# Where the low halves of the attention probabilities are computed: all 64 on VectorE instead of 37 there and 27 on GpSimd

**Trace summary.** The page is one execution under the profiler, slowest core; times in us unless marked ns, Lnnn a source line. Parts: engine busy times, 40 slices in busy tenths (PEclk is TensorE's granted clock), DMA queues, the critical chain, the costliest instruction groups (busy, mean ns, idle before and its releaser), DMA issues.

```text
span 290.2 us, 5999 instructions
## 1 busy us (share of the span) xinstructions
PE 238.3 (82%) x2240; PEld 218.8 (75%) x2240; DVE 193.9 (67%) x389; ACT 151.6 (52%) x297; POOL 146.8 (51%) x207
## 2 busy tenths in 40 slices
PE   7552657786877789989998999899899899798990
PEld 7442536676775779979997999899798798797980
DVE  2453355659969879666896999699888475551605
ACT  4233245547545467666755576656546555345430
POOL 4716557465557758917683867558466223020000
PEclk9966595577879899999999999999999999999997
DMA  6933873161143134105212510341001001010111
GB/s 211 294 100 102 301 207 91 49 165 49 38 128 94 40 90 132 38 21 147 56 40 62 141 56 4 93 129 38 2 2 40 2 2 37 1 38 0 38 36 36
DMA packets 23949, 22.87 MB, mean 79 GB/s; under 512 B 2928, under 2 KB 23664, under 8 KB 23920
## 3 DMA queue, kind: packets, MB, share of 16 engines
q1 hardware_dynamic: 23104, 22.29, 26.1%
q10 hardware_dynamic: 816, 0.20, 0.3%
HBM read 7.60 MB, written 2.10 MB: 33 GB/s over the span
## 4 chain that ended last, share of the span: by engine, by line
PE 69%; DVE 18%; issue 4%; POOL 4%; ACT 2%; DMA 2%; DVEq 0%; POOLq 0%; ACTq 0%
PE p_y L807 19%; PE p_mm L742 6%; PE p_g L742 5%; PE p_mm L744 5%; PE p_mm L743 5%; PE p_s L876 5%; PE p_g L743 5%; PE p_g L744 5%; DVE row_max L642 4%; DVE qk_rest L672 4%; PE p_st L771 3%; PE p_t L751 3%; PE p_o L901 2%; PE p_o L903 2%; PE p_t L845 1%
## 5 line engine op out<-in xcount | busy, mean ns | idle before, releaser
L642 DVE TENSOR_REDUCE row_max<-p_s 128x4 f32<-128x512 f32 x64 | 43.8, 684 | 39.3 <-PE p_s L876 39.2
L807 PE MATMUL p_y<-w_proj_raw,h_act 128*128 128x256 f32 x256 | 61.3, 383 | 0.0
L807 PEld LDWEIGHTS p_y<-w_proj_raw,h_act 128*128 128x128 f32 x256 | 46.3, 190 | 5.1
L456 ACT ACTIVATE prob<-p_st 128x512 f32<-128x512 f32 x64 | 38.0, 593 | 13.4 <-PE p_st L771 11.2
L742 PE MATMUL p_g<-x_hi,w_fc_hi 128*128 128x256 f32 x128 | 39.3, 307 | 1.4 <-DVE x_lo L697 1.4
L876 PE MATMUL p_s<-K,Q 96*128 96x128 bf16 x256 | 28.3, 239 | 14.6 <-DVE row_max L642 8.6
L377 POOL TENSOR_TENSOR prob<-prob 128x512 f16<-128x512 f32 x27 | 32.8, 1218 | 10.0 <-ACT prob L456 10.0
L743 PE MATMUL p_g<-x_lo,w_fc_hi 128*128 128x256 f32 x128 | 36.1, 282 | 0.0
L744 PE MATMUL p_g<-x_hi,w_fc_lo 128*128 128x256 f32 x128 | 36.1, 282 | 0.0
L703 DVE TENSOR_TENSOR prob<-prob 128x512 f16<-128x512 f32 x37 | 36.0, 972 | 0.0
L876 PEld LDWEIGHTS p_s<-K,Q 96*128 96x128 bf16 x256 | 17.7, 106 | 19.7 <-DVE row_max L642 8.8
(11 more groups left out here) (95 smaller groups left out, 594.1 us busy)
## 6 DMA issues: line engine op xcount, KB each, us to landing
K<-parts SPq DMA_DIRECT2D x48, 128.0 KB, 2.4
Q<-parts SPq DMA_DIRECT2D x48, 128.0 KB, 2.4
ctx_raw<-ctx_t SPq DMA_DIRECT2D x8, 256.0 KB, 2.5
out<-X SPq DMA_DIRECT2D x8, 256.0 KB, 2.1
X<-x SPq DMA_DIRECT2D x1, 1024.0 KB, 8.9
w_fc_raw<-wfc_t SPq DMA_DIRECT2D x1, 1024.0 KB, 5.3
w_proj_raw<-wproj_t SPq DMA_DIRECT2D x1, 1024.0 KB, 7.7
X<-x SPq DMA_DIRECT2D x1, 768.0 KB, 6.0
```

The source lines that it names most:

```text
L456: nc.scalar.activation(prob[:, i % PB, :], p_st[:, :], ACT.Exp, scale=SCALE).then_inc(exp_done, 1)
L642: nc.vector.tensor_reduce(row_max[:, n % 3, HQ * q:HQ * (q + 1)], p_s[:, :, :], AX.X, ALU.max).then_inc(max_done, 1)
L807: last = nc.tensor.matmul(p_y[:, k, :], h_act[:, buf, j, toks], W_raw["proj"][:, 2 * i + j, :], start=2 * i + j == 0 and k == 0, stop=2 * ...
```

**Starting point.**

- median of 3 runs: 290.73 us (289.94 to 290.99)
- profiled execution, own time: 292.05 us
- its span: 290.2 us
- PE busy: 238.3 us (82%)
- PE weight loads busy: 218.8 us (75%)
- DVE busy: 193.9 us (67%)
- ACT busy: 151.6 us (52%)
- POOL busy: 146.8 us (51%)
- mean granted TensorE clock: 0.905
- chain that ended last: PE 69%, DVE 18%, POOL 4%

**Reference program.**

```python
def attention(q, k, v, ...):
    Q, K, V = proj(q, w_q, b_q), proj(k, w_k, b_k), proj(v, w_v, b_v)   # (b, 16 heads, 128, 16)
    scores = einsum('bhsd,bhtd->bhst', Q, K) / sqrt(16)
    attn = softmax(scores, axis=-1)
    out = einsum('bhst,bhtd->bhsd', attn, V)
    return out.transpose(0, 2, 1, 3).reshape(B, S, 256) @ w_o.T + b_o
def ffn(x, W_fc, W_proj):
    h = square(relu(x @ W_fc.T))          # 1024 wide
    y = h @ W_proj.T
    # five steps: mem = 0.9 * mem + y - (mem > 1); spikes of the five steps averaged
x = x + attention(layernorm(x), ctx, ctx, ...)
x = x + ffn(layernorm(x), W_fc, W_proj)
```

**Change tried.** VectorE makes the low half of every quarter, at the same place in its loop as before; GpSimd makes none. TensorE waits on one semaphore, and `plo_on_dve` and the second semaphore go. Operands, buffers and the order of everything else stay.

```diff
-    PLO_DVE, PLO_DVE_EARLY, EARLY = (0, 2), (0, 1, 2), 20
-
-    def plo_on_dve(i):
-
-        return i % NQ in (PLO_DVE_EARLY if i < EARLY else PLO_DVE)
...
-                i = quarter_at(u, T_PLO)
-                if i is not None and not plo_on_dve(i):
-
-                    pool.wait_ge(exp_done, i + 1)
-                    nc.gpsimd.tensor_tensor(prob_lo[:, i % PB, :], prob[:, i % PB, :], prob_hi[:, i % PB, :],
-                                            ALU.subtract).then_inc(plo_pool_done, 1)
...
                 i = quarter_at(u, T_PLO)
-                if i is not None and plo_on_dve(i):
+                if i is not None:
 
                     dve.wait_ge(exp_done, i + 1)
                     nc.vector.tensor_tensor(prob_lo[:, i % PB, :], prob[:, i % PB, :], prob_hi[:, i % PB, :],
...
-                    on_dve = sum(plo_on_dve(j) for j in range(i + 1))
-                    if plo_on_dve(i):
-                        pe.wait_ge(plo_done, on_dve)
-                    else:
-                        pe.wait_ge(plo_pool_done, i + 1 - on_dve)
+                    pe.wait_ge(plo_done, i + 1)
```

More of the change, by code:

```diff
@@ L225, in xattn_ffn_program @@
         mt_done, mcopy_done, mrow_in = sem("mt_done"), sem("mcopy_done"), sem("mrow_in")
-        st_done, exp_done, plo_done, plo_pool_done, pv_done = (
-            sem(n) for n in ("st_done", "exp_done", "plo_done", "plo_pool_done", "pv_done"))
+        st_done, exp_done, plo_done, pv_done = (sem(n) for n in ("st_done", "exp_done", "plo_done", "pv_done"))
         inv_done = sem("inv_done")
```

**Effect.** Run time went up by 1.6%.

The full change took 295.25 us in the median of 4 runs (293.53 to 296.98), the kernel before 290.36 us (289.94 to 290.99, now 4 runs): a ratio of 1.0156, 95% interval 1.0109 to 1.0203, about 4.5 us slower. The profiled execution took 296.98 us, with a span of 295.2 us and a mean granted clock of 0.885 (before: 0.905). VectorE's busy time rose from 193.9 to 207.7 us, GpSimd's fell from 146.8 to 117.3 us.

What follows compares the result with a forecast made beforehand. TensorE was taken as the bound from 120 us on, with VectorE near full at 39.4 of 40 us between 160 and 200 us. Sum: 290.7 + 3.4 = 294.1, so 294 us, 8 times in 10 between 290 and 300 us.

Steps and rivals of the forecast that it cites:

- The few low halves moved before 120 us cost little.: Before 120 us: the few low halves moved there cost little; the sum gives them no time of their own.
- TensorE must wait in the crowded quarters: From 120 us on: VectorE's load makes TensorE wait, 2 us between 160 and 200 us, 0.7 us in each neighbouring stretch.
- What returns from GpSimd: Between 160 and 200 us: GpSimd's lower load gives VectorE back 1.6 of 5.3 us added, leaving it at 39.4 of 40.
- The strongest other side, 289 us: All 6.6 us of VectorE's excess goes, over 5.3 us added, and GpSimd's maxima chain runs earlier; chance of faster 0.14.

**Why the time was forecast well and the place was not.**

The forecast was 294 us, slower, with a range of 290 to 300 us; the change measured 295.25 us, and 294.67 us in a second measurement. The direction and the size held by luck: the two largest steps of the sum missed, and their errors cancelled. A loss of 3.4 us was forecast for the steady part, which lost nothing, and nearly none for the early part, which lost 3.4 us.

**The main cause.** From about 61 to 73 us of the kernel before VectorE has no idle time to take added work, and the low halves moved there make the loss; the late ones cost nothing. The row maxima, one per quarter and counted from 0, mark the place. From number 12 to 28 (61 to 107 us before) the kernel before takes 45.59 us and the full change 48.99 us. With only the five early low halves moved it is 49.30 us, and the kernel took 294.55 us; with only the 22 late ones moved it is 45.60 us, and the kernel took 291.17 us, beside 291.86 us of the kernel before in the same measurement. The page before gave the hint: in its 40 slices VectorE shows tenths of 9 in slices 10, 11 and 13, where TensorE shows 6 to 8. These are busy times from number 12 to 17 and from 12 to 28 before, then from 12 to 28 after the full change, with only the five early ones moved, and with the 22 late ones moved and GpSimd kept loaded by spare work (us, then PE, PEld, DVE, ACT, POOL busy, granted clock, DMA share, GB/s):

```profile
61.03:73.02 11.99, 8.50 (x103) 7.46 (x101) 11.96 (x22) 8.36 (x17) 6.50 (x9) 0.78 0.30 82
61.03:106.63 45.60, 34.27 (x378) 30.40 (x376) 39.09 (x78) 26.16 (x55) 27.21 (x40) 0.85 0.29 80
```

```profile
62.54:111.54 49.00, 35.42 (x378) 30.19 (x376) 43.56 (x82) 26.12 (x55) 24.70 (x36) 0.82 0.29 80
```

```profile
60.30:109.60 49.30, 37.54 (x378) 32.87 (x375) 42.95 (x81) 26.34 (x55) 24.22 (x36) 0.76 0.28 76
```

```profile
59.88:105.68 45.80, 32.85 (x378) 29.16 (x376) 39.70 (x77) 26.02 (x55) 27.53 (x40) 0.89 0.29 81
```

VectorE is busy 11.96 of the first 11.99 us; four splits of the feed-forward weights (4.0 us) fall on it beside the attention work between 61 and 107 us. What TensorE waits for in this window is mostly VectorE: 4.4 us for row maxima before, 5.8 us with the five early ones moved. No wait of TensorE in the profile names a low half, so it is not the later place of a low half that costs, but what it pushes back on VectorE. TensorE's clock is also lower where time was lost (0.76 and 0.82, against 0.85 before), and its busy time longer. That seems the smaller part: the full change at 0.82 and the five early ones at 0.76 grew by nearly the same, 3.40 and 3.71 us, and at 0.89, with the early schedule of the kernel before, the window was no shorter (45.80 us). No run held the clock fixed, so the clock's share stays open.

**"The few low halves moved before 120 us cost little."** This is the step that failed most. Four of the five stand in that window, and it grew by 3.4 us. Nearly all of it is there by number 17, when two of the four have run: +3.47 us after the full change, +3.44 us with the five alone. The first delays what is behind it by its own 0.7 us, and the next low half meets a GpSimd instruction and takes 1.38 us in place of 0.75; the second took 1.72 us itself, and the weight split behind it 1.63 us in place of 1.10 us. Of these 3.4 us the two low halves' undisturbed time is about 1.4 us, an estimate from 0.72 us each; the rest fits new meetings with GpSimd. The other two fall where VectorE has idle time and move the delay up and down, between 2.0 and 3.4 us after the full change, without adding to it in the end. The fifth comes behind number 28 and cost nothing that shows. The prediction counted low halves, and not what each engine had to spare where each stood; it looked at the profile from 120 us on only.

**"TensorE must wait in the crowded quarters": 2 us between 160 and 200 us, 0.7 us in each neighbour.** This missed as well. From the 28th to the 60th row maximum it is 104.61 us before and 104.63 us after, and TensorE's waits between 120 and 240 us are the same in both traces, 3.7, 2.1 and 0.6 us in total for its three releasers. With the 22 late low halves moved VectorE is busy 37.34 of 40 us at its fullest, and TensorE still gets its scores' buffer in time. A high share was taken for a wait; the added work went into VectorE's idle time, in which nothing on TensorE depended on it.

**What returns from GpSimd.** The prediction took 1.6 of 5.3 us back between 160 and 200 us, for GpSimd's lower load, and put VectorE at 39.4 us of that stretch; with the 22 late ones moved it stood at 37.34 us. This term was too small. The means of that one stretch are a poor measure of it: the low half fell from 1146 to 915 ns and the spike count from 1398 to 1044 ns, but with only the five early ones moved, which leaves the work of that stretch alone, they were 1162 and 1097 ns. Over the same 32 quarters, from row maximum 28 to 60, VectorE's busy time (third) is this before, with the 22 late ones moved, and with GpSimd kept loaded by spare subtractions besides:

```profile
106.62:211.23 104.61, 99.87 (x1054) 94.02 (x1050) 85.92 (x161) 67.15 (x137) 69.30 (x93) 1.00 0.24 68
```

```profile
105.73:210.31 104.58, 99.85 (x1053) 93.99 (x1050) 91.80 (x176) 66.89 (x137) 51.86 (x78) 1.00 0.25 68
```

```profile
105.68:210.48 104.80, 99.84 (x1053) 93.98 (x1050) 94.55 (x177) 67.21 (x137) 70.35 (x93) 1.00 0.25 68
```

Fifteen low halves were added here, 11.3 us at the median of 0.75 us each, and the busy time rose by 5.9 us: by this estimate 5.4 us came back. With GpSimd as loaded as before 2.6 us came back still. So about half hangs on GpSimd's lower load, and the rest on where the instructions happened to meet. None of it showed in the time: the kernel took 291.73 us with the spare work and 291.17 us without, within the scatter of either.

**How such a meeting goes.** In the trace with the five early ones moved, GpSimd's instruction ran from 72.42 to 73.69 us, VectorE's low half started at 72.57 and ended at 74.29 us; then GpSimd's next one, started at 73.65, took 1.61 us (1.16 us before), and VectorE's next ended 0.55 us after it. By these times the two took turns, whole instructions at a time. The Trainium skill, page "SBUF — State Buffer", section "SBUF: two separate sides", says that the port pair both engines use is an exclusive lock, and counts a VectorE instruction with two SBUF inputs among those that take it against a GpSimd instruction that reads SBUF. By that rule, these traces agree: the low half and the spike count, the stretched ones, read two SBUF inputs, while the row maximum, which reads PSUM alone, stays at 682 to 686 ns between 160 and 200 us in every trace.

**The strongest other side, 289 us, if all of the stretch had gone and more than paid for the added work,** did not come. With only the late ones moved about half of the added work came back over the 32 quarters, and the kernel was no faster beyond its scatter, since TensorE bounds that part (busy 38.77 of 40 us between 160 and 200 us, before as well as with the 22 moved).

**What stays over.** The first measurement lay 4.5 us over the kernel before by its ratio, and the moved work explains 3.4 us. In its trace the kernel is 1.51 us late before the first changed instruction; in a second trace of the same kernel it was 0.94 us early there. The granted clock over the first 40 us does not tell the two apart (0.69 and 0.70, against 0.74 before); from 40 to 60 us it was 0.50 in the late one and 0.66 in the early one (0.60 before). The second measurement's ratio, 1.0117, is 3.4 us. What decides the clock of the start was not tested.

**What to carry to other kernels.**

Ask stage by stage what each engine has to spare before pricing a move: here 5 of 27 moved instructions cost the whole 3.4 us, nearly all of it by the time two of them had run, because the receiving queue had no gap there (11.96 of 11.99 us busy) and the second fell beside GpSimd instructions; 22 cost nothing, because TensorE bounded their stretch. A receiver that is 93% busy is not yet a bound; the sign of one is a wait on the bounding engine that names it. A ruler, such as one recurring instruction read in both traces, finds the place of a loss, and an offset that is there before the first changed instruction is to be taken off first. To compare an engine's busy time in two traces, take the stretch between the same two instructions and not between the same two times.

**What the runs showed of the hardware that was not expected.**

The steady part repeats closely: 32 quarters took between 104.58 and 104.80 us in all six traces, with the granted clock at 1.00 from 120 to 270 us. Apart from what the change costs, nearly all of the scatter arises ahead of that: the start of row maximum 12 ranged from 59.88 to 62.54 us over the six traces. How far VectorE's instructions are stretched beside GpSimd depends on where they meet and not on GpSimd's load alone: between 160 and 200 us, with GpSimd busy 27.3 and 27.5 of 40 us, the low half and the spike count averaged 888 and 1120 ns in one trace and 1146 and 1398 ns in another. Two traces of one and the same kernel, the full change, had 946 and 1039 ns, and 863 and 1204 ns, there.
